# A gated cross-attention and expert block: who makes the low halves of the probabilities, and when GpSimd adds the output bias to x

## The chip, the cores and the metric

The kernel runs on one core of one Trainium2 chip. Its five engines have a queue each and run at the same time: TensorE (PE; its weight loads have a lane of their own in the trace, PEld), VectorE (DVE), ScalarE (ACT), GpSimd (POOL) and SyncE (SP), which here only starts the transfers. They order each other by semaphores that the code waits on. The metric is the device time of one execution in microseconds (us), as the median of several runs.

## The reference, cut to what matters

For each of 32 rows (256 positions of 256 numbers) the block adds a gated cross-attention with a small two-layer net, and then a gated top-2-of-8 expert layer:

```python
q = (layernorm(x) @ Wq + bq); k = (y @ Wk + bk); v = (y @ Wv + bv)       # 16 heads of 16, 77 keys
out = softmax(q k^T / 4) v                                               # per head
x = x + tanh(g_xattn) * (relu(out @ W1 + b1) @ W2 + b2)
p = softmax(max(layernorm(x) @ gate_W + gate_b, 1e-4))
w = max(p, 0.1) on the two largest p, 0 elsewhere, divided by its sum
x = x + tanh(g_ffn) * sum_e w_e * (layernorm(x) @ expert_W[e] + expert_b[e]) / 2
```

## The kernel before, in words

Products that need more than one 16-bit pass are made of halves: a number is kept as a high half and a low half (number minus high half), and a product is three passes, low by high, high by low and high by high. So nearly every operand has an instruction that makes the high half (often on ScalarE) and one that subtracts it (on VectorE or GpSimd). The attention's exponentials come in eight groups of two heads: ScalarE makes `p_f` (32 bits) and `p_hi` (16 bits) of each group (L568, L569), and `p_lo = p_f - p_hi` (77x512) is made by GpSimd (`POOL_LOW`, L380) for groups 1, 3, 4, 5, 6 and by VectorE (`VECTOR_LOW`, L1213) for 0, 2, 7. TensorE's `attend` of a group (first line L825) waits for that group's `p_lo`.

The 32 rows run through a pipeline written out by hand. In step s every engine does, in an order fixed in its `step` function, parts of up to four rows: the front of row b = s (transposes of x and y, keys, values, queries, scores for the maximum), the middle of row m = s-1 (scores, exponentials, attention, the two-layer net, second norm), the gate and experts of row e = s-2, and the last experts of row f = s-3. Each engine works off its own list, and waits where a semaphore asks for it.

What the change touches, in the order of a step:

- `second_norm` (VectorE, L1335): `xn` of the row's two halves t = 0, 1 from `x1`, mean and `rstd`. GpSimd makes `rstd` by a power (L368), first for t = 0, then for t = 1. TensorE transposes `xn` right after (`second_norm_transposes`, L966), then transposes the next row's `xn` (`transposes_x`, L763). ScalarE copies the second norm's transposes (`x2T_hi`, L638), VectorE subtracts (`x2T_lo`, L1340), and TensorE's transposes of y (L790) wait for that.
- `x_with_bias` (GpSimd, L373): `xb = x + bias` of row n = s+1, 128x512, issued behind the second `rstd`. It waits for `x1_done` of an earlier row alone. Behind it on GpSimd stand the two additions of scaled experts (`bias_sum`, L412 and L414), and then the first `p_lo` of the next step.
- On VectorE, at a step's start: `p_lo` of group 0, the first three operations of the gate (`graw`, `gm`, `gshift`, L1357 to L1363), a second `p_lo`, then the gate's comparison of pairs (`gdiff`, `gbeat`, `gcount`, L1367 to L1372), the bias of keys and values (`kv`, L1243), `gsum`, `gfloor` (L1377), the bias of queries (`q`), `gw`, `q_hi` (L1255). TensorE's `high_transposes` (L871) need `q_hi`.
- `expert_biases` (TensorE, L844): two products of 256 columns into one bank, back to back; `bias_copy` (ScalarE, L561) reads both.

The functions that the diff touches, and what calls them:

Of the kernel before, what the change touches and what calls it, by code (L numbers as in the profile page):

```python
# [24 lines left out]
P = 128  # L25
B, N, D = 32, 256, 256
# [6 lines left out]
T = N // P  # L33
# [13 lines left out]
EARLY = 7 + 5  # L47
CONSTS = EARLY + 1 + 8
PARTS = 4
POOL_LOW = (1, 3, 4, 5, 6)  # L50
VECTOR_LOW = (0, 2, 7)
FIRST_LOW = 7
QUAD = 32
SCALED = (2, 3)
# [8 lines left out]
def gated_block(nc, x, y, g_xattn, g_ffn, Wq, bq, Wk, bk, Wv, bv, W1, b1, W2, b2,  # L63
# [5 lines left out]
    with ExitStack() as ctx:  # L69
        def sb(name, shape, dt=F32):  # L70
            return ctx.enter_context(nc.sbuf_tensor(name, shape, dt))
# [4 lines left out]
        def sem(name):  # L76
            return ctx.enter_context(nc.semaphore(name))
# [15 lines left out]
        eb_stack = sb("eb_stack", [3 * QUAD, D], F32R)  # L93
# [63 lines left out]
        combT = sb("combT", [3 * QUAD, N], F32R)  # L157
# [51 lines left out]
        oT_in_psum, oT_hi_done, oT_lo_done = sem("oT_in_psum"), sem("oT_hi_done"), sem("oT_lo_done")  # L209
# [4 lines left out]
        ve2_done, rstd2_done, xn2_done = sem("ve2_done"), sem("rstd2_done"), sem("xn2_done")  # L214
# [6 lines left out]
        combT_in_psum, combT_done = sem("combT_in_psum"), sem("combT_done")  # L221
        bias_in_psum, bias_copied, acc_done = sem("bias_in_psum"), sem("bias_copied"), sem("acc_done")
# [7 lines left out]
        def at_least(eng, semaphore, value):  # L230

            if value > 0:
                eng.wait_ge(semaphore, value)
# [6 lines left out]
        def row(pair, u, d):  # L240

            return pair + (u + d) // 2, (u + d) % 2, 2 * pair + u + d
# [6 lines left out]
        def rows_to(count):  # L249

            return min(count, B)
# [16 lines left out]
        def has(s, d):  # L268
            return 0 <= s + d < B
# [60 lines left out]
        def _(pool):  # L330
# [39 lines left out]
            def x_with_bias(b, u):  # L370

                at_least(pool, x1_done, 2 * (b - 2))
                pool.tensor_tensor(xb[:, b % 3], x_sb[:, u], b2g_rows[:].unsqueeze(1).to_broadcast([P, T, D]),  # L373
                                   ALU.add).then_inc(xb_done, 1)

# [78 lines left out]
            def step(pair, u, s):  # L454
# [8 lines left out]
                if has(s, -1):  # L463
                    for g in POOL_LOW:
                        p_low(m, g)
# [31 lines left out]
        def _(act):  # L497
# [54 lines left out]

            def combT_copy(b):
                act.wait_ge(combT_in_psum, b + 1)
                at_least(act, bias_in_psum, b)
                act.activation(combT[:], G_COMB[0:3 * QUAD, 0:N], ACT.Copy).then_inc(combT_done, 1)

            def bias_copy(b, u):
                act.wait_ge(bias_in_psum, b + 1)
                at_least(act, acc_done, b - 1)  # L560
                act.activation(bias_sum[:, u].rearrange("p t d -> p (t d)"), G_BIAS[:], ACT.Copy).then_inc(bias_copied, 1)  # L561

# [165 lines left out]
        def _(pe):  # L728
# [8 lines left out]
            def stack_constants():  # L737
                pe.wait_ge(consts_ready, CONSTS)
# [68 lines left out]
            def attend(b, u, g):  # L807
# [4 lines left out]
                if b == 0 and g == FIRST_LOW:  # L812
                    pe.wait_ge(p_lo_pool, len(POOL_LOW) + 1)
                elif g in VECTOR_LOW:
                    pe.wait_ge(p_lo_vector, len(VECTOR_LOW) * b + VECTOR_LOW.index(g) + (0 if b else 1))
                else:
                    pe.wait_ge(p_lo_pool, len(POOL_LOW) * b + POOL_LOW.index(g) + (2 if b else 1))
                r, half = g % RING, g // 4
# [17 lines left out]
                                      comb_stack[:, t].rearrange("p c e -> p (c e)"), ident32[:])  # L836
                mm.then_inc(combT_in_psum, 1)

            def expert_biases(b):

                pe.wait_ge(combT_done, b + 1)
                at_least(pe, oT_lo_done, rows_to(b + 2))
                for t in range(T):
                    mm = pe.matmul(G_BIAS[:, t * D:(t + 1) * D], combT[:, t * P:(t + 1) * P], eb_stack[:],  # L844
                                   start=True, stop=True)
                mm.then_inc(bias_in_psum, 1)

            def keys_values(b):
                pe.wait_ge(yT_lo_done, b + 1)
# [26 lines left out]
            def scores_for_max(b, i):  # L876

                t, c = divmod(i, len(MAX_CHUNKS))
                if i == 0:
                    pe.wait_ge(qhT_done, b + 1)  # L880
                    pe.wait_ge(k_block_done, 2 * b + 1)
                if i == 1:
                    pe.wait_ge(k_block_done, 2 * b + 2)
                if i < 2:
                    at_least(pe, o_done, 4 * b - 2 + 2 * i)
                else:
                    pe.wait_ge(max_taken, 6 * b + i - 1)
                at = 0
                for h, n in MAX_CHUNKS[c]:
                    mm = pe.matmul(S[i % 2][:, at * M:(at + n) * M], qhT[:, h // PAIRS, t * P:(t + 1) * P],  # L890
                                   k_block[:, h:h + n, :], start=True, stop=True)
                    at += n
                mm.then_inc(max_scores, 1)
# [95 lines left out]
            def step(pair, u, s):  # L989

                _, _, b = row(pair, u, 0)
                _, mu, m = row(pair, u, -1)
                _, eu, e = row(pair, u, -2)
                _, fu, f = row(pair, u, -3)
                front, mid, first, last = has(s, 0), has(s, -1), has(s, -2), has(s, -3)
# [53 lines left out]
                if s == B + 1:  # L1049
                    experts(e, eu, 1, s - 2)  # L1050
                    combT_transposes(e, eu)
                    experts(e, eu, 2, s - 2)
                    expert_biases(e)
                    experts(e, eu, 3, s - 2)
                    experts(e, eu, 4, s - 2)
                    experts(e, eu, 5, s - 2)
# [5 lines left out]
                    scores_for_max(b, 1)  # L1062
                if first and s <= B:
                    experts(e, eu, 1, s - 2)
                    expert_biases(e)
                if front:
                    scores_for_max(b, 2)
                if s == 0:
                    stack_constants()
                if front:  # L1070
# [33 lines left out]
        def _(dve):  # L1104
# [105 lines left out]
            def p_low(b, g):  # L1210
                r = g % RING
                dve.wait_ge(exps_done, 16 * b + 2 * g + 2)
                dve.tensor_tensor(p_lo[:, r].rearrange("m h n -> m (h n)"), p_f[:, r, :],  # L1213
                                  p_hi[:, r].rearrange("m h n -> m (h n)"), ALU.subtract).then_inc(p_lo_vector, 1)
# [24 lines left out]
            def kv_with_bias(b):  # L1239
                dve.wait_ge(kv_in_psum, b + 1)  # L1240
                at_least(dve, k_lo_done, b)
                at_least(dve, v_split, 2 * b)
                dve.tensor_tensor(kv[:], G_KV[0:M, :], bkv_rows[:], ALU.add).then_inc(kv_done, 1)  # L1243
# [147 lines left out]
            def step(pair, u, s):  # L1391

                _, _, b = row(pair, u, 0)
                _, mu, m = row(pair, u, -1)
                e_pair, eu, e = row(pair, u, -2)
                f_pair, fu, f = row(pair, u, -3)
                n_pair, nu, n = row(pair, u, 1)
                front, mid, first, last = has(s, 0), has(s, -1), has(s, -2), has(s, -3)
# [19 lines left out]
                if s == 1:  # L1418
                    second_layer_low()
                if mid:  # L1420
                    p_low(m, 2)
                if first:
                    gate(e, eu, 4)
                    gate(e, eu, 5)
                    gate(e, eu, 6)
                if front:
                    kv_with_bias(b)
                if s == 1:
                    first_layer_low()
                if first:  # L1430
# [133 lines left out]
```

## Time and profile before

| | |
|---|---|
| median of 3 runs | 962.02 us (961.08 to 963.27) |
| the profiled execution | 961.05 us |
| its span, from first to last instruction | 959.2 us |
| TensorE busy | 924.1 us (96%) |
| VectorE busy | 835.9 us (87%) |
| ScalarE busy | 721.3 us (75%) |
| GpSimd busy | 633.1 us (66%) |

Of the span, the first steps and the last ones run with engines that wait for weights or have no row left; from about 97 us to about 912 us each step is the same. A share near 100% there doesn't say that no time is lost: an instruction that is drawn out by a wait counts as busy from its start to its end. The chain that ended last lies on TensorE for 87% of the span.

### The profile page before, as it was taken

Reading aid. Unit: us, or ns where it says so; the run is one execution under the profiler, and the core shown is the slowest. Engines: PE = TensorE matmul, PEld = TensorE weight load, DVE = VectorE, ACT = ScalarE, POOL = GpSimd, SP = SyncE. Lnnn points to the kernel's source line nnn. Section 1 sums busy time; section 2 is a strip of 40 time slices with the busy share of each in tenths; the row PEclk is TensorE's granted clock in tenths of the full one; section 3 lists DMA queues with packets and bytes.
Section 4 is the critical chain, followed back from the end, with each engine's and each line's share of the span. In section 5 each row is a group of like instructions: output and inputs, shape, how many; then the busy total and the mean of one; then the engine's idle time right before and its main releaser. Section 6 shows DMA issues by size and latency. Waiting matters only on the chain.

```text
span 959.2 us, 26133 instructions
## 1 busy us (share of the span) xinstructions
PE 924.1 (96%) x9410; PEld 671.2 (70%) x9410; DVE 835.9 (87%) x2108; ACT 721.3 (75%) x1517; POOL 633.1 (66%) x793
## 2 busy tenths in 40 slices
PE   4779999999999999999999999999999999999997
PEld 2557777777777777777777777777777777777763
DVE  5776989988998988999898899889889988988876
ACT  4856878877787877778787778778777878877661
POOL 5635776667677666767766766766676676667643
PEclk8578999999999999999999999999999999999999
DMA  6000000000000000000000000000000000000000
GB/s 205 29 15 1 26 27 15 26 26 23 16 26 26 15 26 26 18 22 26 15 26 26 26 13 26 27 15 26 26 25 13 27 26 15 26 13 13 13 13 23
DMA packets 17615, 24.61 MB, mean 26 GB/s; under 512 B 2814, under 2 KB 9168, under 8 KB 17488
## 3 DMA queue, kind: packets, MB, share of 16 engines
q1 hardware_dynamic: 17488, 22.94, 7.6%
q8 instruction: 77, 1.26, 0.5%
q14 instruction: 50, 0.41, 0.1%
HBM read 14.54 MB, written 8.39 MB: 24 GB/s over the span
## 4 chain that ended last, share of the span: by engine, by line
PE 87%; POOL 4%; issue 4%; DVE 3%; ACT 1%; POOLq 0%; DVEq 0%; ACTq 0%
PE e L754 31%; PE g L754 19%; PE t L939 8%; PE t L803 6%; PE s L890 4%; PE g L956 3%; PE s L826 2%; PE s L827 2%; PE s L825 2%; PE g L966 2%; PE g L763 1%; PE g L901 1%; PE g L790 1%; PE t L924 1%; POOL p_lo L380 1%
## 5 line engine op out<-in xcount | busy, mean ns | idle before, releaser
L380 POOL TENSOR_TENSOR p_lo<-p_f,p_hi 77x512 f16<-77x512 f32 x161 | 188.2, 1184 | 90.0 <-ACT p_hi L569 90.0
L754 PE MATMUL e<-we_hi,x2T_lo 128*128 128x512 f16 x496 | 189.1, 381 | 0.0
L754 PE MATMUL e<-we_lo,x2T_hi 128*128 128x512 f16 x496 | 188.8, 381 | 0.0
L754 PE MATMUL e<-we_hi,x2T_hi 128*128 128x512 f16 x496 | 188.8, 381 | 0.0
L568 ACT ACTIVATE p_f<-t 77x512 f32<-77x512 f32 x256 | 153.1, 598 | 17.0 <-PE t L803 13.5
L569 ACT ACTIVATE p_hi<-t 77x512 f16<-77x512 f32 x256 | 153.0, 598 | 0.0
L1230 DVE SCALAR_TENSOR_TENSOR acc<-e,comb,acc 128x256 f32<-128x256 f32 x307 | 146.1, 476 | 4.1 <-PE e L754 0.8
L1280 DVE TENSOR_REDUCE row_max<-s 128x6 f32<-128x462 f32 (+1 forms) x192 | 107.8, 576 | 6.2 <-PE s L890 4.3
L365 POOL TENSOR_TENSOR ve<-mv,ln_eps 128x1 f32<-128x1 f32 x64 | 14.7, 229 | 142.8 <-DVE mv L1331 142.8
L825 PE MATMUL s<-v_hi,p_lo 77*128 77x17 f16 x1024 | 98.1, 172 | 5.4 <-POOL p_lo L380 5.3
L825 PEld LDWEIGHTS s<-v_hi,p_lo 77*128 77x128 f16 x1024 | 84.1, 97 | 25.5 <-issue 10.4
L647 ACT ACTIVATE scaled<-e,comb 128x256 f32<-128x256 f32 x126 | 56.4, 475 | 59.2 <-PE e L754 59.2
L434 POOL TENSOR_TENSOR k_block<-own_head,khT 128x616 f16<-128x616 f16 x64 | 93.8, 1467 | 4.3 <-ACT khT L599 4.3
L827 PE MATMUL s<-v_hi,p_hi 77*128 77x17 f16 x1024 | 96.3, 170 | 0.0
L826 PE MATMUL s<-v_lo,p_hi 77*128 77x17 f16 x1024 | 96.3, 171 | 0.0
L803 PE MATMUL t<-qsT,kz 128*77 128x256 f16 x512 | 91.9, 283 | 2.0 <-ACT p_hi L569 2.0
L754 PEld LDWEIGHTS e<-we_hi,x2T_hi 128*128 128x128 f16 x496 | 48.5, 98 | 59.3 <-issue 1.1
L826 PEld LDWEIGHTS s<-v_lo,p_hi 77*128 77x128 f16 x1024 | 82.7, 97 | 7.7 <-issue 0.3
L827 PEld LDWEIGHTS s<-v_hi,p_hi 77*128 77x128 f16 x1024 | 81.6, 96 | 0.0
L616 ACT ACTIVATE h_hi<-g,b_scaled 128x256 fp32r<-128x256 f32 x128 | 60.9, 476 | 22.2 <-PE g L754 22.2
L939 PE MATMUL t<-w_hi,h_lo 128*128 128x256 f32 x256 | 75.3, 294 | 0.5 <-DVE h_lo L1313 0.4
L1335 DVE TENSOR_SCALAR xn<-x,mv,rstd 128x256 f32<-128x256 f32 x64 | 54.6, 852 | 22.7 <-POOL rstd L368 22.7
(195 smaller groups left out, 2910.6 us busy)
## 6 DMA issues: line engine op xcount, KB each, us to landing
x_sb<-in_x SPq DMA_DIRECT2D x32, 256.0 KB, 2.6
out<-acc SPq DMA_DIRECT2D x31, 256.0 KB, 2.0
we_f<-in_L_ffn_expert_W SPq DMA_DIRECT2D x2, 1024.0 KB, 10.2
y_sb<-in_ctx SPq DMA_DIRECT2D x32, 57.8 KB
w_f<-in_L_xattn_W SPq DMA_DIRECT2D x2, 512.0 KB, 7.2
wq_f<-in_L_xattn_Wq SPq DMA_DIRECT2D x1, 256.0 KB, 4.3
out<-acc SPq DMA_DIRECT2D x2, 128.0 KB, 1.7
wkv_f<-in_L_xattn_Wk SPq DMA_DIRECT2D x1, 192.0 KB, 2.8
```

The lines of the kernel that those rows point to most:

```text
L380: pool.tensor_tensor(p_lo[:, r].rearrange("m h n -> m (h n)"), p_f[:, r, :], p_hi[:, r].rearrange("m h n -> m (h n)"), ALU.subtract).then_ ...
L434: pool.tensor_tensor(k_block[:, c * PAIRS:(c + 1) * PAIRS, :], own_head[:], khT[:, c, :].unsqueeze(1).to_broadcast([P, PAIRS, M]), ALU.mul ...
L568: act.activation(p_f[:, r, :], TT[g % 2][0:M, :], ACT.Exp, scale=SCALE).then_inc(exps_done, 1)
L569: act.activation(p_hi[:, r].rearrange("m h n -> m (h n)"), TT[g % 2][0:M, :], ACT.Exp, scale=SCALE).then_inc(exps_done, 1)
L754: mm = pe.matmul(out_ap, a, c, start=(first and i == 0), stop=(last and i == n - 1))
L803: mm = pe.matmul(TT[g % 2][0:M, e * N:(e + 1) * N], kz[:, g, e, :], qsT[:, g, :], start=True, stop=True)
L825: pe.matmul(dst, lo, v_hi[:, u, h, :], start=True, stop=False)
L826: pe.matmul(dst, hi, v_lo[:, u, h, :], start=False, stop=False)
L827: mm = pe.matmul(dst, hi, v_hi[:, u, h, :], start=False, stop=True)
L939: mm = pe.matmul(T_DOWN[t][:, 0:D], a[:, c, rows], w[:, c, :], start=(c == 0 and i == 0), stop=(c == HC - 1 and i == 2))
L1230: dve.scalar_tensor_tensor(out=acc[:, u, t, :], in0=BANK[product_banks(r)[i]][:, j * D:(j + 1) * D], scalar=comb[:, u, t, 2 * c + j:2 * c ...
L1280: dve.tensor_reduce(row_max[:, t, h:h + n], S[i % 2][:, 0:n * M].rearrange("p (h m) -> p h m", h=n), AX.X, ALU.max).then_inc(max_taken, 1)
```

## The change

```diff
-POOL_LOW = (1, 3, 4, 5, 6)
-VECTOR_LOW = (0, 2, 7)
+POOL_LOW = (2, 3, 4, 5, 6)
+VECTOR_LOW = (0, 1, 7)
...
                 at_least(pool, x1_done, 2 * (b - 2))
+                at_least(pool, xn2_done, 2 * (b - 1))
                 pool.tensor_tensor(xb[:, b % 3], x_sb[:, u], b2g_rows[:].unsqueeze(1).to_broadcast([P, T, D]),
...
-                at_least(act, bias_in_psum, b)
+                at_least(act, bias_in_psum, 2 * b)
...
-                act.wait_ge(bias_in_psum, b + 1)
+                act.wait_ge(bias_in_psum, 2 * b + 2)
...
-            def expert_biases(b):
-
-                pe.wait_ge(combT_done, b + 1)
-                at_least(pe, oT_lo_done, rows_to(b + 2))
-                for t in range(T):
-                    mm = pe.matmul(G_BIAS[:, t * D:(t + 1) * D], combT[:, t * P:(t + 1) * P], eb_stack[:],
-                                   start=True, stop=True)
-                mm.then_inc(bias_in_psum, 1)
+            def expert_biases(b, t):
+
+                if t == 0:
+                    pe.wait_ge(combT_done, b + 1)
+                    at_least(pe, oT_lo_done, rows_to(b + 2))
+                pe.matmul(G_BIAS[:, t * D:(t + 1) * D], combT[:, t * P:(t + 1) * P], eb_stack[:],
+                          start=True, stop=True).then_inc(bias_in_psum, 1)
...
                 if first and s <= B:
                     experts(e, eu, 1, s - 2)
-                    expert_biases(e)
+                    expert_biases(e, 0)
                 if front:
                     scores_for_max(b, 2)
+                if first and s <= B:
+                    expert_biases(e, 1)
...
                 if mid:
-                    p_low(m, 2)
+                    p_low(m, 1)
+                if front:
+                    kv_with_bias(b)
                 if first:
                     gate(e, eu, 4)
                     gate(e, eu, 5)
                     gate(e, eu, 6)
-                if front:
-                    kv_with_bias(b)
```

Four things: GpSimd's `xb` waits for both halves of the second norm of the row in the middle; group 1's `p_lo` goes to VectorE and group 2's to GpSimd; VectorE's `kv` moves ahead of `gdiff`; and the second product of the experts' biases is issued behind the third product of scores for the maximum.

On GpSimd, at a step's end, this stands before (in brackets the semaphores that an instruction waits for):

```order
L365 TENSOR_TENSOR ve<-mv,ln_eps 128x1 [waits mv2_done]
L368 TENSOR_TENSOR rstd<-ve,minus_half 128x1 [waits xn2_done,ve2_done]
L373 TENSOR_TENSOR xb<-x_sb,b2g_rows 128x512 [waits x1_done]
L412 TENSOR_TENSOR bias_sum<-bias_sum,scaled 128x512 [waits expert_scaled,bias_copied]
L414 TENSOR_TENSOR bias_sum<-bias_sum,scaled 128x512 [waits scaled_added]
L380 TENSOR_TENSOR p_lo<-p_f,p_hi 77x512 [waits exps_done] x5
```

and this with the change:

```order
L365 TENSOR_TENSOR ve<-mv,ln_eps 128x1 [waits mv2_done]
L368 TENSOR_TENSOR rstd<-ve,minus_half 128x1 [waits xn2_done,ve2_done]
L374 TENSOR_TENSOR xb<-x_sb,b2g_rows 128x512 [waits xn2_done,x1_done]
L413 TENSOR_TENSOR bias_sum<-bias_sum,scaled 128x512 [waits expert_scaled,bias_copied]
L415 TENSOR_TENSOR bias_sum<-bias_sum,scaled 128x512 [waits scaled_added]
L381 TENSOR_TENSOR p_lo<-p_f,p_hi 77x512 [waits exps_done] x5
```

The order is the same; `xb` has one more semaphore, and the five `p_lo` are those of groups 2 to 6 where they were of 1 and 3 to 6.

On VectorE, at a step's start (the two `p_lo` rows are of groups 0 and 2 here), this stands before:

```order
L1213 TENSOR_TENSOR p_lo<-p_f,p_hi 77x512 [waits exps_done]
L1357 SCALAR_TENSOR_TENSOR graw<-g,w_unscale,gb_rows 128x2x8 [waits gate_op,gate_in_psum]
L1361 TENSOR_REDUCE gm<-graw 128x2 [waits gate_op]
L1363 SCALAR_TENSOR_TENSOR gshift<-graw,gm 128x16 [waits gate_op]
L1213 TENSOR_TENSOR p_lo<-p_f,p_hi 77x512 [waits exps_done]
L1367 TENSOR_TENSOR gdiff<-gshift 128x128 [waits gate_op]
L1370 TENSOR_TENSOR gbeat<-gdiff,beat_from 128x128 [waits gate_op]
L1372 TENSOR_REDUCE gcount<-gbeat 128x16 [waits gate_op]
L1243 TENSOR_TENSOR kv<-g,bkv_rows 77x512 [waits v_split,k_lo_done,kv_in_psum]
L1375 TENSOR_REDUCE gsum<-gexp 128x2 [waits gate_op,gate_exp]
```

and this with the change (the second `p_lo` is now of group 1):

```order
L1216 TENSOR_TENSOR p_lo<-p_f,p_hi 77x512 [waits exps_done]
L1360 SCALAR_TENSOR_TENSOR graw<-g,w_unscale,gb_rows 128x2x8 [waits gate_op,gate_in_psum]
L1364 TENSOR_REDUCE gm<-graw 128x2 [waits gate_op]
L1366 SCALAR_TENSOR_TENSOR gshift<-graw,gm 128x16 [waits gate_op]
L1216 TENSOR_TENSOR p_lo<-p_f,p_hi 77x512 [waits exps_done]
L1246 TENSOR_TENSOR kv<-g,bkv_rows 77x512 [waits v_split,k_lo_done,kv_in_psum]
L1370 TENSOR_TENSOR gdiff<-gshift 128x128 [waits gate_op]
L1373 TENSOR_TENSOR gbeat<-gdiff,beat_from 128x128 [waits gate_op]
L1375 TENSOR_REDUCE gcount<-gbeat 128x16 [waits gate_op]
L1378 TENSOR_REDUCE gsum<-gexp 128x2 [waits gate_op,gate_exp]
```

Only `kv` has moved, up by three rows.

## Rows read from the trace of the kernel before

**Rows 1.** Busy time by stretch: from:to, length, each engine's busy time, TensorE's clock.

```profile
97.00:912.00 815.00, 814.57 (x8524) 596.87 (x8523) 735.28 (x1880) 641.76 (x1358) 562.46 (x692) 1.00 0.07 22
65.20:75.50 10.30, 9.89 (x83) 7.54 (x82) 6.48 (x17) 6.49 (x16) 3.45 (x3) 0.50 0.09 33
```

**Rows 2.** Waits of the whole span: who for whom, us in total, times, longest.

```profile
PEld g L966 <- DVE xn L1335: 10.3, 31, 1.8
```

**Rows 3.** Instructions in time, transposes of step 17: start, length, [idle before].

```profile
518.18 0.83 PE L966 MATMUL g<-ident,xn 128*128 128x128 f32 x4
518.85 0.60 PE L763 MATMUL g<-ident,xn 128*128 128x128 f32 x4
...
518.57 0.20 PEld L966 LDWEIGHTS g<-ident,xn 128*128 128x128 f32 x2 [0.24 <-DVE xn L1335]
```

**Rows 4.** Instructions in time, second norm, same step, with GpSimd and ScalarE.

```profile
516.08 0.38 DVE L1335 TENSOR_SCALAR xn<-x,mv,rstd 128x256 f32<-128x256 f32 x1
517.10 1.27 POOL L373 TENSOR_TENSOR xb<-x_sb,b2g_rows 128x512 f32<-128x512 f32 x1
517.16 1.35 DVE L1335 TENSOR_SCALAR xn<-x,mv,rstd 128x256 f32<-128x256 f32 x1 [0.71 <-POOL rstd L368]
518.47 0.48 ACT L647 ACTIVATE scaled<-e,comb 128x256 f32<-128x256 f32 x1
519.09 1.27 POOL L412 TENSOR_TENSOR bias_sum<-bias_sum,scaled 128x512 f32<-128x512 f32 x1 [0.72 <-ACT scaled L647]
```

**Rows 5.** Instructions in time: two `scaled` in a row; then x2T, transposes of y.

```profile
511.95 0.84 ACT L647 ACTIVATE scaled<-e,comb 128x256 f32<-128x256 f32 x2
...
519.05 0.60 ACT L638 ACTIVATE x2T_hi<-g 128x512 f16<-128x512 f32 x1
519.68 0.69 DVE L1340 TENSOR_TENSOR x2T_lo<-g,x2T_hi 128x512 f16<-128x512 f32 x1 [0.25 <-ACT x2T_hi L638]
520.49 0.17 PEld L790 LDWEIGHTS g<-ident,y_sb 77*96 77x96 f32 x2 [0.45 <-issue]
```

**Rows 6.** Instructions in time, start of step 18: gate, low halves, the attention of group 1.

```profile
520.44 1.27 POOL L414 TENSOR_TENSOR bias_sum<-bias_sum,scaled 128x512 f32<-128x512 f32 x1
521.55 0.70 DVE L1213 TENSOR_TENSOR p_lo<-p_f,p_hi 77x512 f16<-77x512 f32 x1
522.33 1.17 POOL L380 TENSOR_TENSOR p_lo<-p_f,p_hi 77x512 f16<-77x512 f32 x1 [0.62 <-ACT p_hi L569]
522.64 0.88 DVE L1363 SCALAR_TENSOR_TENSOR gshift<-graw,gm 128x16 f32<-128x16 f32 x1
523.45 0.68 DVE L1213 TENSOR_TENSOR p_lo<-p_f,p_hi 77x512 f16<-77x512 f32 x1
523.68 0.10 PEld L825 LDWEIGHTS s<-v_hi,p_lo 77*128 77x128 f16 x1
```

**Rows 7.** Instructions in time, step 33: `gshift` of the last row, with GpSimd idle.

```profile
942.43 0.17 DVE L1363 SCALAR_TENSOR_TENSOR gshift<-graw,gm 128x16 f32<-128x16 f32 x1
```

**Rows 8.** Instructions in time, step 18 further on: GpSimd, VectorE, TensorE.

```profile
525.14 2.28 POOL L380 TENSOR_TENSOR p_lo<-p_f,p_hi 77x512 f16<-77x512 f32 x2 [1.65 <-ACT p_hi L569]
...
525.67 0.66 DVE L1377 SCALAR_TENSOR_TENSOR gfloor<-gsum,gexp 128x16 f32<-128x16 f32 x1
527.37 0.41 DVE L1255 CAST q_hi<-q 128x512 f16<-128x512 f32 x1
...
528.33 0.28 PE L871 MATMUL g<-ident,q_hi 128*128 128x128 f16 x2
```

**Rows 9.** Instructions in time, step 32, where keys and values are no longer made.

```profile
917.20 1.55 POOL L380 TENSOR_TENSOR p_lo<-p_f,p_hi 77x512 f16<-77x512 f32 x1 [0.22 <-ACT p_hi L569]
...
917.76 1.13 DVE L1370 TENSOR_TENSOR gbeat<-gdiff,beat_from 128x128 f32<-128x128 f32 x1
```

**Rows 10.** Instructions in time, step 1: the second norm's transposes of t = 1.

```profile
64.42 0.44 PE L966 MATMUL g<-ident,xn 128*128 128x128 f32 x2 [1.55 <-DVE xn L1335]
```

**Rows 11.** Instructions in time: weight loads of the experts' biases.

```profile
506.58 0.39 PEld L844 LDWEIGHTS g<-eb_stack,combT 96*128 96x128 f32 x2
```

More of the change, by code:

```diff
@@ L1064, in step @@
                     experts(e, eu, 1, s - 2)
-                    expert_biases(e)
+                    expert_biases(e, 0)
                 if front:
                     scores_for_max(b, 2)
+                if first and s <= B:
+                    expert_biases(e, 1)
                 if s == 0:
```

## The prediction

> **What bounds the kernel now.** I read busy time by stretch first, because it says which engine leaves no room. From 97 us to 912 us TensorE is busy for 814.57 of 815.00 us at the full granted clock of 1.00, VectorE for 90% of it, ScalarE for 79%, GpSimd for 69% [rows 1]. So an edit pays here only if it shortens TensorE's own list, and no edit takes a column from it. What is left are stalls hidden inside "busy": an instruction that waits is drawn out. I looked for them in the waits, and then by comparing equal instructions in the order of time. The waits name one on this change's path: TensorE's weight loads of L966 wait for VectorE's `xn`, 31 times, 10.3 us in all [rows 2]. In the order of time, four transposes of the second norm take 0.83 us, and the four of the first norm right behind them, of the same shape, 0.60 us; the third weight load was idle 0.24 us before it [rows 3]. So TensorE loses 0.23 us there in each full step.
>
> Why `xn` is late stands on the two engines beside it [rows 4]. `xn` of t = 0 takes 0.38 us. That of t = 1 takes 1.35 us and ends at 518.51, right behind GpSimd's `xb`, which began 0.06 us before it and ends at 518.37. The same instruction on the same shape is 0.97 us longer while GpSimd works. VectorE's `gshift` shows it again: 0.88 us, ended with GpSimd's `p_lo` (522.33 + 1.17 = 523.50), against 0.17 us where GpSimd has nothing to do [rows 6, 7]. In these pairs one engine waits until the other's instruction is over.
>
> **`xb` waits for the second norm.** With it `xn` of t = 1 runs alone: 517.16 + 0.38 = 517.54. TensorE wants it two transposes after 518.18, so the 0.23 us are gone. `xb` starts at about 517.6 and ends at 518.9. Behind it on GpSimd stand the two `bias_sum`; the first starts at 519.09 today because ScalarE's `scaled` ends at 518.95, so the delayed `xb` still ends before that and moves neither them nor the first `p_lo` [rows 4]. SP's load of a later x waits for `xb` too and goes 0.5 us later; that row's statistics are taken most of a step afterwards.
>
> What is late next? TensorE's transposes of y wait for `x2T_lo`, which ends at 520.37, and their weight load comes 0.12 us later at 520.49; before it stands ScalarE's `x2T_hi`, which starts 0.04 us after the transposes end at 519.01 [rows 3, 5]. The transposes would end at 518.78. ScalarE is in `scaled` then, begun at 518.47; of two `scaled` in a row the second begins 0.36 us after the first (0.84 - 0.48), so `x2T_hi` can begin at 518.83, and the whole chain moves up by 0.22 us [rows 4, 5]. If ScalarE had to finish `scaled` first (518.95) it would move up by 0.10 us. I take 0.22, since that is what two neighbours on ScalarE show.
>
> **Group 1's `p_lo` goes to VectorE.** This can cost. TensorE's first weight load for group 1 comes at 523.68 without any wait, so with 0.22 us gained it comes at 523.46 [rows 6]. GpSimd is free from 521.71 (520.44 + 1.27), and its next `p_lo` is now group 2's, whose exponentials come two ScalarE instructions after group 1's, which GpSimd took up at 522.33. So `gshift`, issued at 522.64, has no GpSimd instruction beside it and takes 0.17 us: 522.64 + 0.17 = 522.81 [rows 6, 7]. The first `p_lo` in front of it doesn't move up: it ends at 522.25, 0.54 us behind the `bias_sum` that ends at 521.71, and `bias_sum` stays where it is. The second `p_lo` ends at 524.13 today, 0.61 us after `gshift` (523.52); so it would end at 523.42. TensorE sees a VectorE result 0.06 us later at `xn` (518.51 to 518.57) and 0.12 us later at the transposes of y [rows 3 to 5]. That makes 523.48 to 523.54 against 523.46: a stall of 0.02 to 0.08 us. Bounds: below, 0; above, all of the 0.22. I take 0.04, nearer to the wait for a single semaphore, as here.
>
> Group 2's `p_lo` on GpSimd can't start before VectorE's `p_lo` ends at 523.42; even at 1.17 us it ends at 524.6, and TensorE's attention of group 2 stands behind all products of the queries. It costs nothing.
>
> **`kv` ahead of `gdiff`.** Nothing on TensorE's path asks for it: `high_transposes` come at 528.33 [rows 8]. The three comparisons now fall beside GpSimd's group 2. They are covered by the next thing that holds VectorE up anyway: `gfloor` is 0.66 us today and ends at 526.33, right behind the first of two `p_lo` of GpSimd (525.14 + 1.14) [rows 8]. As long as `gfloor` is issued before that, everything behind it stays. Price 0 with that cover; without it, the slower rival below.
>
> **The split biases.** The two weight loads take 0.39 us together [rows 11], 0.20 us each. Today the second lies beside the first product of 256 columns, afterwards beside a product of 308 columns. Between -0.03 and +0.06 us a step, an estimate from the difference in cover; I take 0. ScalarE's `bias_copy` comes some 0.15 us later, in front of an idle stretch.
>
> **The sum.** `xb` is issued beside a second norm in steps 1 to 30. In steps 2 to 30: 29 x (0.22 - 0.04) = 5.2 us. In step 1 TensorE has nothing else and was idle 1.55 us before that load [rows 10], so the whole 1.35 - 0.38 = 0.97 us shows. Steps 31 to 34 have no `xb`; there only the `p_lo` change places, and I leave 0.5 us either way for them. Together 6.2 us off the profiled execution's 961.05 us (span 959.2 us and 1.85 us around it): 954.9 us. The median of the runs shown, 962.02 us, lies 1.0 us above the profiled one; from there the forecast is 955.8 us. Its own range: with no stall at group 1 and the split at its best 8 us off, with 0.08 us of stall and the split at its worst 3.3 us off, so 954.0 to 958.7 us.
>
> **Rivals.**
>
> Given back in full. If the first `p_lo` on VectorE is held a little longer than it is today, or TensorE needs 0.25 us to see it, the attention of group 1 eats the 0.22 us each step; only step 1 remains: 961.0 us. For it: the margin I work out there is a few hundredths, and negative. Against it: two observed delays both leave most of the gain.
>
> Given back in half, because ScalarE finishes `scaled` first: 29 x 0.10 + 0.97 = 3.9 us, so 958.1 us. Against it stands the pair with 0.36 us between starts.
>
> Slower. `gbeat` in step 32 took 1.13 us and ended at 918.89, 0.14 us behind GpSimd's `p_lo` (917.20 + 1.55) [rows 9]: it is held as `gshift` is. In the changed order it is issued after group 2's `p_lo` and `gdiff`: GpSimd gets going at 523.42 and ends at about 524.6, `gdiff` 0.14 us later, so `gbeat` is issued near 524.77. Group 3's `p_lo` on GpSimd is issued at 525.14 - 0.22 = 524.92 [rows 8]. If `gbeat` comes after that, it waits one more `p_lo`, 1.15 us, and with it `gfloor`, `q` and `q_hi`, which ends at 527.78 today, 0.55 us before TensorE wants it at 528.33 [rows 8]. A stall of 1.15 - 0.55 = 0.60 us in 30 steps is 18 us against 6 gained: 973.8 us. It decides at 0.15 us, the margin between 524.77 and 524.92. The Trainium skill speaks for this rival (SBUF — State Buffer, "Who interferes with whom"): a VectorE instruction with two SBUF inputs contends with a GpSimd instruction that reads SBUF, and whichever is issued first keeps the shared ports to its end. By that rule the issue order decides, and `gbeat` has two SBUF inputs; the trace agrees where both can be seen, `gbeat` 1.13 us in step 32, and no row here shows the new neighbours.
>
> Faster. From 65.2 to 75.5 us, right behind the 1.55 us of idling in step 1, TensorE had a granted clock of 0.50 [rows 1, 10], its lower level. If 0.58 us of idling doesn't bring that fall about, up to half of 10.3 us comes back: 962.02 - 6.2 - 5.1 = 950.7 us. Against it: other waits of step 2 lie in that stretch, so less than 5.1 is likely.
>
> **How the numbers follow.** Forecast 0.50, half given back 0.14, faster 0.12, given back in full 0.11, slower 0.13. A difference under 0.2% (1.9 us) can't be told from none. Faster takes the forecast, the half and the clock: 0.76; same 0.11; slower 0.13. The range leaves out the slower rival and little else: 950.0 to 963.0 us.
>
> **What would show it.** Right: `xn` of t = 1 near 0.38 us, four transposes of L966 in 0.60 us, `gshift` near 0.17 us, a step of about 0.2 us less. At group 1's weight load a wait for `p_lo` of VectorE of under 0.1 us shows the second step right, one of 0.2 us or more shows it wrong. `gbeat` near 1.2 us and TensorE waiting for `q_hi` show the slower rival. What would make the prediction wrong is a VectorE or GpSimd instruction that gets a new neighbour I have not listed, and holds up a result that TensorE takes at once.

## The result: slower, and the profile after

The changed kernel takes 988.47 us (median of 4 runs, 987.75 to 989.42), the kernel before 961.55 us beside it (4 runs, 959.89 to 963.27): a ratio of 1.0279, 95% interval 1.0264 to 1.0293. The forecast was 955.8 us. The profiled execution has a span of 987.2 us, 28.0 us more than before.

The groups of instructions show which ones changed (line, engine, operation, tiles, count | busy us, mean ns of one | idle before). First of the kernel before:

```profile
L434 POOL TENSOR_TENSOR k_block<-own_head,khT 128x616 f16<-128x616 f16 x64 | 93.8, 1467 | 4.3 <-ACT khT L599 4.3
...
L1213 DVE TENSOR_TENSOR p_lo<-p_f,p_hi 77x512 f16<-77x512 f32 x95 | 69.0, 726 | 2.8 <-ACT p_hi L569 2.7
...
L1370 DVE TENSOR_TENSOR gbeat<-gdiff,beat_from 128x128 f32<-128x128 f32 x32 | 10.2, 318 | 1.1
```

and of the changed one:

```profile
L1216 DVE TENSOR_TENSOR p_lo<-p_f,p_hi 77x512 f16<-77x512 f32 x95 | 106.8, 1124 | 2.2 <-ACT p_hi L570 2.2
...
L435 POOL TENSOR_TENSOR k_block<-own_head,khT 128x616 f16<-128x616 f16 x64 | 80.8, 1264 | 4.8 <-ACT khT L600 4.8
...
L1373 DVE TENSOR_TENSOR gbeat<-gdiff,beat_from 128x128 f32<-128x128 f32 x32 | 34.9, 1090 | 1.1
```

On the same shapes VectorE's `p_lo` and `gbeat` became longer and GpSimd's `k_block` shorter. TensorE's waits say which of them costs (us in total, times, longest):

```profile
PE s L826 <- DVE p_lo L1216: 26.2, 30, 1.0
...
PEld s L826 <- DVE p_lo L1216: 29.2, 30, 1.2
...
PEld g L966 <- DVE xn L1338: 2.1, 2, 1.2
```

The wait for `xn` has nearly gone, as forecast (2.1 us, 2 times; 10.3 us, 31 times, in [rows 2]). In its place TensorE's attention waits 30 times for a `p_lo` of VectorE, 0.97 us each. A step, from its first transpose of L764 (L763 before) to the next one's, grew from 28.12 to 29.10 us (medians of 27 steps).

Now in the order of time (start, length, [idle before]). At the end of step 17 (beside [rows 3] and [rows 4]):

```profile
531.68 0.41 DVE L1338 TENSOR_SCALAR xn<-x,mv,rstd 128x256 f32<-128x256 f32 x1 [0.71 <-POOL rstd L368]
...
532.70 0.60 PE L966 MATMUL g<-ident,xn 128*128 128x128 f32 x4
533.24 0.63 PE L764 MATMUL g<-ident,xn 128*128 128x128 f32 x4
```

`xn` of t = 1 takes 0.41 us where it took 1.35, and the four transposes 0.60 us where they took 0.83. At the start of step 18 (beside [rows 6]):

```profile
537.16 0.17 DVE L1366 SCALAR_TENSOR_TENSOR gshift<-graw,gm 128x16 f32<-128x16 f32 x1
537.25 0.68 DVE L1216 TENSOR_TENSOR p_lo<-p_f,p_hi 77x512 f16<-77x512 f32 x1
537.85 0.68 DVE L1246 TENSOR_TENSOR kv<-g,bkv_rows 77x512 f32<-77x512 f32 x1
538.46 0.28 DVE L1370 TENSOR_TENSOR gdiff<-gshift 128x128 f32<-128x128 f32 x1
538.77 1.14 DVE L1373 TENSOR_TENSOR gbeat<-gdiff,beat_from 128x128 f32<-128x128 f32 x1
...
537.66 2.10 POOL L381 TENSOR_TENSOR p_lo<-p_f,p_hi 77x512 f16<-77x512 f32 x1 [1.44 <-ACT p_hi L570]
```

`gshift` is free, as forecast. But GpSimd's `p_lo` of group 2 takes 2.10 us and ends at 539.76. In the traces here a `p_lo` of GpSimd that had to wait ends 1.01 to 1.04 us after the VectorE instruction that it waited for (in [rows 9] at 918.75, `gdiff` there at 917.73). 1.03 us before 539.76 is 538.73, the end of `gdiff`: it was kept out through `p_lo` of group 1, `kv` and `gdiff`. Then `gbeat` is kept out in its turn. Seven microseconds later this is what it comes to:

```profile
541.49 0.59 DVE L1383 SCALAR_TENSOR_TENSOR gw<-gcount,gfloor 128x16 f32<-128x16 f32 x1
...
544.38 1.96 DVE L1216 TENSOR_TENSOR p_lo<-p_f,p_hi 77x512 f16<-77x512 f32 x1
...
543.40 1.17 POOL L381 TENSOR_TENSOR p_lo<-p_f,p_hi 77x512 f16<-77x512 f32 x1
544.53 1.26 POOL L435 TENSOR_TENSOR k_block<-own_head,khT 128x616 f16<-128x616 f16 x1
545.75 0.70 POOL L402 TENSOR_TENSOR comb_stack<-comb,zeros 128x32 fp32r<-128x32 f32 x1
...
543.80 0.29 ACT L600 ACTIVATE khT<-g 128x154 f16<-128x154 f16 x1
...
546.39 0.18 PE L826 MATMUL s<-v_hi,p_lo 77*128 77x17 f16 x1 [0.87 <-DVE p_lo L1216]
```

The same place of the kernel before:

```profile
529.75 0.74 DVE L1213 TENSOR_TENSOR p_lo<-p_f,p_hi 77x512 f16<-77x512 f32 x1
...
528.77 1.17 POOL L380 TENSOR_TENSOR p_lo<-p_f,p_hi 77x512 f16<-77x512 f32 x1
529.90 1.70 POOL L434 TENSOR_TENSOR k_block<-own_head,khT 128x616 f16<-128x616 f16 x1
...
529.50 0.29 ACT L599 ACTIVATE khT<-g 128x154 f16<-128x154 f16 x1
```

In both, VectorE's `p_lo` of group 7 is issued 0.19 us before GpSimd's `p_lo` of group 6 ends (544.57 - 544.38; 529.94 - 529.75), and both it and `k_block` want to go on from there. Before, VectorE went first (its `p_lo` ends at 530.49, `k_block` is held to 531.60). Now `k_block` goes first (to 545.79) and `p_lo` ends at 546.34; TensorE, which wants it at once, stands still. One difference leads from there to the cause: `khT`, for which `k_block` waits, ended 0.11 us before `k_block` was issued (529.90 - 529.79), and now ends 0.44 us before (544.53 - 544.09).

### The profile page after: what moved, and what is told of

Same layout as the page of the kernel before. It is cut to its first block, busy times and chain, and to the rows that moved or that the text cites. A ratio compares the mean times of both kernels' runs of the same rounds, so it can differ in the third digit from the quotient of the medians.

```text
span 987.2 us, 26162 instructions
## 1 busy us (share of the span) xinstructions
PE 926.6 (94%) x9410; PEld 675.3 (68%) x9410; DVE 846.2 (86%) x2108; ACT 716.9 (73%) x1517; POOL 668.1 (68%) x793
## 4 chain that ended last, share of the span: by engine, by line
PE 55%; DVE 27%; issue 11%; ACT 4%; POOL 1%; DVEq 0%; ACTq 0%; POOLq 0%
PE e L755 20%; DVE p_lo L1216 10%; PE g L755 10%; PE t L939 9%; PE s L890 3%; DVE gbeat L1373 3%; DVE acc L1233 3%; PE g L956 3%; ACT p_f L569 2%; PE g L764 2%; DVE kv L1246 2%; DVE gw L1383 2%; PE g L901 1%; PE g L966 1%; PE s L826 1%
## 5 line engine op out<-in xcount | busy, mean ns | idle before, releaser
L381 POOL TENSOR_TENSOR p_lo<-p_f,p_hi 77x512 f16<-77x512 f32 x161 | 220.6, 1399 | 59.0 <-ACT p_hi L570 59.0
L826 PE MATMUL s<-v_hi,p_lo 77*128 77x17 f16 x1024 | 101.4, 173 | 30.5 <-DVE p_lo L1216 26.2
L1216 DVE TENSOR_TENSOR p_lo<-p_f,p_hi 77x512 f16<-77x512 f32 x95 | 106.8, 1124 | 2.2 <-ACT p_hi L570 2.2
L828 PE MATMUL s<-v_hi,p_hi 77*128 77x17 f16 x1024 | 99.2, 171 | 0.0
L827 PE MATMUL s<-v_lo,p_hi 77*128 77x17 f16 x1024 | 99.1, 171 | 0.0
L435 POOL TENSOR_TENSOR k_block<-own_head,khT 128x616 f16<-128x616 f16 x64 | 80.8, 1264 | 4.8 <-ACT khT L600 4.8
L607 ACT ACTIVATE oT_hi<-g 128x512 f16<-128x512 f32 x32 | 19.1, 597 | 87.8 <-PE g L901 87.8
```

Source lines behind the costliest of these rows:

```text
L381: pool.tensor_tensor(p_lo[:, r].rearrange("m h n -> m (h n)"), p_f[:, r, :], p_hi[:, r].rearrange("m h n -> m (h n)"), ALU.subtract).then_ ...
L826: pe.matmul(dst, lo, v_hi[:, u, h, :], start=True, stop=False)
L827: pe.matmul(dst, hi, v_lo[:, u, h, :], start=False, stop=False)
L828: mm = pe.matmul(dst, hi, v_hi[:, u, h, :], start=False, stop=True)
```

## The experiments

The first theory, written down ahead of the first four runs: GpSimd's list is late since `p_lo` of group 2 was kept out; so `k_block` is ready early, takes the place of `p_lo` of group 7, and TensorE waits. The rivals: the wait of `xb` costs; the place of `kv` costs by itself; or there are several losses.

**The wait of `xb` alone**, in the kernel before:

```diff
+                at_least(pool, xn2_done, 2 * (b - 1))
```

> The kernel before with one edit: GpSimd's xb waits for both halves of the second norm. Theory (the loss sits at the boundary between GpSimd's p_lo of group 6 and k_block, and comes from GpSimd's list being late behind VectorE's new order at a step's start): this edit does not touch that place, so it gives what the recorded sum gave for it, 29 x 0.22 + 0.97 = 7.4 us, or 954 to 956 us. Rival A (the wait itself makes GpSimd late and costs the loss): over 980 us. Rival B (the gain of the second norm is lost elsewhere on TensorE's path): 960 to 962 us.

952.87 us, ratio 0.9909 (0.9895 to 0.9924). Rivals A and B fall. A step takes 27.90 us, 0.22 less, exactly the forecast term. The whole is 9.5 us, 2 us more than the expected 7.4. The two profiled executions lie 8.4 us apart, and 1.9 us of it come ahead of step 3 (which starts at 94.90 us, before at 96.80), where the sum has 0.97 + 0.22 = 1.2 us. In step 2 the granted clock was 0.97, against 0.50 in [rows 1] (columns: stretch, length, busy us of PE, PEld, DVE, ACT, POOL, granted clock, DMA share, GB/s):

```profile
65.20:75.50 10.30, 7.97 (x134) 6.54 (x134) 8.95 (x21) 9.71 (x22) 6.58 (x6) 0.97 0.12 33
```

That the wait brings this clock is not shown: of other kernels with it, the changed one had 0.59 in this stretch and the next one below 0.61.

**The changed kernel with `kv` back behind the gate's pairs:**

```diff
                     p_low(m, 1)
-                if front:
-                    kv_with_bias(b)
                 if first:
                     gate(e, eu, 4)
                     gate(e, eu, 5)
                     gate(e, eu, 6)
+                if front:
+                    kv_with_bias(b)
```

> The changed kernel with kv put back behind gdiff, gbeat and gcount. Theory: GpSimd's p_lo of group 2 is then held only by VectorE's p_lo of group 1 and gdiff (0.28 us), not by kv as well (0.68 us), so GpSimd's list is no longer late when k_block could start, VectorE's p_lo of group 7 takes 0.7 us again, and the time is 955 to 958 us. Rival A (the exchange of groups 1 and 2 or the wait of xb is what costs, kv is innocent): 985 us or more. Rival C (the place of gbeat: it was the recorded slower rival): gbeat then comes earlier, and the time falls, but with p_lo of group 7 still near 1.95 us.

953.15 us, ratio 0.9911 (0.9896 to 0.9926): everything is back, and the time lies 2 us below the expected 955 to 958 us.

```profile
519.24 0.68 DVE L1216 TENSOR_TENSOR p_lo<-p_f,p_hi 77x512 f16<-77x512 f32 x1
519.84 0.28 DVE L1370 TENSOR_TENSOR gdiff<-gshift 128x128 f32<-128x128 f32 x1
520.16 1.14 DVE L1373 TENSOR_TENSOR gbeat<-gdiff,beat_from 128x128 f32<-128x128 f32 x1
...
519.66 1.49 POOL L381 TENSOR_TENSOR p_lo<-p_f,p_hi 77x512 f16<-77x512 f32 x1 [1.45 <-ACT p_hi L570]
...
525.79 0.29 ACT L600 ACTIVATE khT<-g 128x154 f16<-128x154 f16 x1
...
526.04 0.74 DVE L1216 TENSOR_TENSOR p_lo<-p_f,p_hi 77x512 f16<-77x512 f32 x1
...
526.19 1.70 POOL L435 TENSOR_TENSOR k_block<-own_head,khT 128x616 f16<-128x616 f16 x1
```

`p_lo` of group 2 is held by `p_lo` of group 1 and `gdiff` but not by `kv`, `khT` ends 0.11 us before `k_block`, and `p_lo` of group 7 takes 0.74 us. `gbeat` takes 1.14 us just as in the changed kernel, and that costs nothing: rival C, my recorded slower rival, is not the cause.

**`kv` moved ahead of `gdiff` in the kernel before:**

```diff
+                if front:
+                    kv_with_bias(b)
                 if first:
                     gate(e, eu, 4)
...
-                if front:
-                    kv_with_bias(b)
```

> The kernel before with one edit: kv ahead of gdiff. There p_lo of group 2 on VectorE stands in front of kv, and GpSimd's p_lo of group 1 is over before; GpSimd's next, of group 3, comes 2.3 us later. Theory: nothing of GpSimd's is held by kv, so the time is that of the kernel before within 2 us (960 to 963 us). Rival (kv ahead of the gate is itself the cost, since the gate's pairs and what hangs on them come later): 975 us or more.

960.92 us, ratio 0.9991 (0.9976 to 1.0005). The place of `kv` alone costs nothing.

**`k_block` held back until `p_lo` of group 7 is done**, in the changed kernel:

```diff
                 pool.wait_ge(khT_done, b + 1)
+                if c == 0 and b > 1:
+                    at_least(pool, p_lo_vector, 3 * (b - 1) + 2)
```

> The changed kernel with one wait more: GpSimd's first k_block waits until VectorE's p_lo of group 7 is done. Theory: the whole loss of a step is the k_block that gets the shared port ahead of this p_lo; with it out of the way p_lo of group 7 takes about 0.7 us, TensorE's gap of 1.04 us in front of its group is gone, and 28 steps x 1.0 us come back: 957 to 961 us. Rival (GpSimd's late list costs in other places too, such as comb_stack, q or k_lo): 970 to 985 us, with a new wait on TensorE elsewhere.

970.18 us, ratio 1.0089 (1.0062 to 1.0116). Half of the loss comes back, the theory's 957 to 961 us don't; the rival's range held. `p_lo` of group 7 takes 0.74 us, but TensorE now waits for `k_block`:

```profile
PE s L892 <- POOL k_block L437: 11.3, 31, 1.8
```

That wait was my own doing in part (`k_block` starts only when `p_lo` is over), so the next runs ask more finely. They put two theories on what passes the port on (I call port what the two engines share in these pairs): H1, an instruction that ends passes it to the next of its own engine if that is ready; H2, who asks first gets it.

**`k_block` made ready late, but not held:** it waits for the `acc` in front of `p_lo` of group 7.

```diff
                 pool.wait_ge(khT_done, b + 1)
+                if c == 0 and b >= 3:
+                    at_least(pool, expert_added, 2 * len(ADDED) * (b - 3) + 2 * ADDED.index(6) + 2)
```

> The changed kernel with one wait more: GpSimd's first k_block waits for VectorE's acc of the seventh product (the one in front of p_lo of group 7), which ends 0.11 us before GpSimd's p_lo of group 6 does. k_block could start then when it starts now, so the wait alone costs GpSimd nothing; only the time at which k_block is ready changes, from 0.44 us before its issue to none. Theory H1 (at its end an instruction passes the port on to the next of its own engine if that one is already ready, else to the other engine): p_lo of group 7 now gets it, takes about 0.74 us, k_block about 1.70 us as before the change, and the time is 960 to 965 us. Rival H2 (something else decides, such as the time at which VectorE asks): p_lo of group 7 stays at 1.95 us and the time at 986 to 990 us.

963.17 us, ratio 1.0011 (1.0000 to 1.0022), inside H1's range and 23 us away from H2's.

```profile
532.38 0.73 DVE L1218 TENSOR_TENSOR p_lo<-p_f,p_hi 77x512 f16<-77x512 f32 x1
...
531.40 1.17 POOL L381 TENSOR_TENSOR p_lo<-p_f,p_hi 77x512 f16<-77x512 f32 x1
532.60 1.64 POOL L437 TENSOR_TENSOR k_block<-own_head,khT 128x616 f16<-128x616 f16 x1
```

`k_block` is issued 0.03 us after `p_lo` of group 6 ends (532.57), and VectorE goes first. Since VectorE had asked before that, an order of asking would give the same; the next run tells the two apart. This run also splits the loss. A step takes 28.25 us: 0.34 us more than the 27.91 us with `kv` behind the gate, and `k_block` ends 0.34 us later in the step (13.00, 12.66 us). TensorE falls back by 0.25 us at an expert's product that waits for VectorE's `acc` (28 such waits of weight loads, one with `kv` behind the gate), and by 0.09 us more at the scores that wait for `k_block`. The other 0.85 us of the changed kernel's step (about 25 of the 35 us between 988.47 and 953.15) hang on the order at this one boundary.

**VectorE asks earlier:** `p_lo` of group 7 in front of that `acc`.

```diff
+                if mid and m > 0:
+                    p_low(m, 7)
                 if last:
                     add_expert(f_pair, f, fu, 6, 1, s - 3)
...
-                if mid and m > 0:
-                    p_low(m, 7)
```

> The changed kernel with VectorE's p_lo of group 7 one place earlier, in front of the acc that it follows now, so that it asks for the port some 0.6 us before GpSimd's p_lo of group 6 ends, not 0.19 us. H1 (GpSimd's ready k_block keeps the port, however long VectorE has waited): p_lo of group 7 ends where it ends now, after k_block, and the acc behind it is 1.9 us late; 986 to 996 us. H2 (who asks first gets it): it ends 0.55 us after p_lo of group 6, k_block takes 1.70 us, and the time is 955 to 966 us.

990.96 us, ratio 1.0300 (1.0280 to 1.0319).

```profile
545.89 2.40 DVE L1216 TENSOR_TENSOR p_lo<-p_f,p_hi 77x512 f16<-77x512 f32 x1
...
546.50 1.25 POOL L435 TENSOR_TENSOR k_block<-own_head,khT 128x616 f16<-128x616 f16 x1
```

VectorE's instruction was issued 0.61 us before `k_block`, 0.16 us before `khT` ended (546.05), and still ended 0.54 us after `k_block` (548.29, 547.75). The Trainium skill (SBUF — State Buffer, "Who interferes with whom") says that whichever instruction issues first gets the shared pair; by that rule VectorE would have gone first here. The measurement decides: it didn't, and H2 falls.

**Groups exchanged and `kv` moved, without the wait of `xb`**, in the kernel before:

```diff
-POOL_LOW = (1, 3, 4, 5, 6)
-VECTOR_LOW = (0, 2, 7)
+POOL_LOW = (2, 3, 4, 5, 6)
+VECTOR_LOW = (0, 1, 7)
...
-                    p_low(m, 2)
+                    p_low(m, 1)
+                if front:
+                    kv_with_bias(b)
...
-                if front:
-                    kv_with_bias(b)
```

> The kernel before with two edits: groups 1 and 2 exchanged, and kv ahead of gdiff; xb does not wait. Theory (these two together are the whole loss of 1.2 us a step against the same kernel with kv behind the gate's pairs): 960.9 + 28 x 1.19 = 994 us, within 4 us, with p_lo of group 7 near 1.95 us. Rival (the wait of xb is needed for it, since it moves the second norm and so GpSimd's list against VectorE's): 958 to 964 us.

961.00 us, ratio 0.9993 (0.9980 to 1.0006). Here my theory fell: two of the edits are not enough. The trace shows what the third one does:

```profile
523.66 0.68 DVE L1213 TENSOR_TENSOR p_lo<-p_f,p_hi 77x512 f16<-77x512 f32 x1
524.35 0.69 DVE L1243 TENSOR_TENSOR kv<-g,bkv_rows 77x512 f32<-77x512 f32 x1
524.96 0.56 DVE L1367 TENSOR_TENSOR gdiff<-gshift 128x128 f32<-128x128 f32 x1
...
524.21 1.16 POOL L380 TENSOR_TENSOR p_lo<-p_f,p_hi 77x512 f16<-77x512 f32 x1 [1.58 <-ACT p_hi L569]
```

`kv` starts 0.01 us after `p_lo` of group 1 ends (524.34), not 0.08 us before it, as in the changed kernel (537.85 against 537.93). GpSimd comes in at the end of `p_lo`, and it is `gdiff` that is held (0.56 us). With the wait of `xb`, TensorE, and the keys and values that it makes for `kv`, come 0.2 us earlier against VectorE's two `p_lo`, which still stand behind `bias_sum`: in a step's own time `p_lo` of group 1 moved from 3.89 to 4.01 us, the end of TensorE's last product for `kv` from 4.55 to 4.46 us, and `kv`, which began 0.04 us after that product, only from 4.59 to 4.62 us. So `kv` is there without a gap. This run leaves out the split biases too, but they are not the third edit: in the run with the wait of `xb` alone, without them, that product ends at 4.46 us and the second `bias_sum` at 2.98 us, as in the changed kernel (4.46, 2.99). The next runs test the gap.

**`kv` between `gdiff` and `gbeat`**, in the changed kernel:

```diff
-                if front:
-                    kv_with_bias(b)
                 if first:
                     gate(e, eu, 4)
+                if front:
+                    kv_with_bias(b)
+                if first:
                     gate(e, eu, 5)
```

> The changed kernel with kv one place later: p_lo of group 1, gdiff, kv, gbeat, gcount. kv takes one input from SBUF and one from PSUM. Theory R (VectorE keeps the shared port through instructions that it issues back to back, whatever their inputs, and gives it up at the first gap of its own): gdiff and kv follow without a gap, so GpSimd's p_lo of group 2 comes in only after kv, ends about 2.1 us after it was issued, p_lo of group 7 takes 1.95 us, and the time is 984 to 990 us as with kv in front. Rival P (only an instruction with two SBUF inputs holds GpSimd, so the port is free at the end of gdiff): p_lo of group 2 takes about 1.49 us, as with kv behind the gate's pairs, and the time is 952 to 956 us.

953.09 us, ratio 0.9907 (0.9889 to 0.9925). Theory R falls; rival P's numbers come true.

```profile
518.91 0.28 DVE L1370 TENSOR_TENSOR gdiff<-gshift 128x128 f32<-128x128 f32 x1
519.11 0.68 DVE L1246 TENSOR_TENSOR kv<-g,bkv_rows 77x512 f32<-77x512 f32 x1
519.71 0.65 DVE L1373 TENSOR_TENSOR gbeat<-gdiff,beat_from 128x128 f32<-128x128 f32 x1
...
518.72 1.50 POOL L381 TENSOR_TENSOR p_lo<-p_f,p_hi 77x512 f16<-77x512 f32 x1 [1.44 <-ACT p_hi L570]
```

`kv` follows `gdiff` without a gap, and GpSimd still comes in at the end of `gdiff` (520.22 - 1.03 = 519.19). What differs from the changed kernel is what stands behind `kv`: here `gbeat`, which needs the result of `gdiff`; there `gdiff`, which had been ready since `gshift`.

**A gap ahead of `kv`**, in the changed kernel: it waits for the `p_lo` in front of it on its own engine.

```diff
                 dve.wait_ge(kv_in_psum, b + 1)
+                if b > 1:
+                    dve.wait_ge(p_lo_vector, 3 * (b - 1) + 1)
```

> The changed kernel with one wait more: VectorE's kv waits for the p_lo of group 1 in front of it. The two run one after the other anyway; the wait only takes away their overlap of 0.08 us at the boundary, so that VectorE has nothing issued when its p_lo of group 1 ends. Theory (VectorE keeps the shared port into kv and on to gdiff because kv is already issued when p_lo of group 1 ends; with xb unchanged kv came 0.02 us after that end, and GpSimd got in): GpSimd's p_lo of group 2 starts at the end of group 1's and ends some 1.3 us after its issue, not 2.1; everything behind it is on time, and the time is 952 to 956 us. Rival (kv's place ahead of gdiff is what costs, whatever the gap): 985 us or more.

955.72 us, ratio 0.9941 (0.9923 to 0.9959). A wait that delays `kv` by some 0.16 us takes 33 us off the time:

```profile
520.46 0.68 DVE L1216 TENSOR_TENSOR p_lo<-p_f,p_hi 77x512 f16<-77x512 f32 x1
521.23 0.69 DVE L1248 TENSOR_TENSOR kv<-g,bkv_rows 77x512 f32<-77x512 f32 x1
521.83 0.47 DVE L1372 TENSOR_TENSOR gdiff<-gshift 128x128 f32<-128x128 f32 x1
...
520.87 1.29 POOL L381 TENSOR_TENSOR p_lo<-p_f,p_hi 77x512 f16<-77x512 f32 x1 [1.44 <-ACT p_hi L570]
```

**The gap one place later:** `gdiff` waits for `kv`.

```diff
+                if first and front:
+                    dve.wait_ge(kv_done, b + 1)
                 if first:
                     gate(e, eu, 4)
```

> The changed kernel with the gap one place later: gdiff waits for the kv in front of it, so p_lo of group 1 and kv still follow without a gap, and gdiff comes some 0.03 us after kv's end. Theory K (kv, though it needs only one input from SBUF, holds the port when it follows an instruction that held it): GpSimd's p_lo of group 2 starts at kv's end and takes 1.85 to 1.95 us; gdiff and gbeat then each wait for a p_lo of GpSimd; 980 us or more. Theory L (kv does not hold it; VectorE kept it for gdiff, which was ready behind kv, and a gdiff that is not ready gives it up): p_lo of group 2 starts at the end of group 1's, takes about 1.3 us, gdiff about 0.5 us, and the time is 952 to 957 us.

955.61 us, ratio 0.9939 (0.9919 to 0.9960): theory L, and K falls.

```profile
518.42 0.68 DVE L1216 TENSOR_TENSOR p_lo<-p_f,p_hi 77x512 f16<-77x512 f32 x1
519.02 0.68 DVE L1246 TENSOR_TENSOR kv<-g,bkv_rows 77x512 f32<-77x512 f32 x1
519.74 0.54 DVE L1370 TENSOR_TENSOR gdiff<-gshift 128x128 f32<-128x128 f32 x1
...
518.83 1.29 POOL L381 TENSOR_TENSOR p_lo<-p_f,p_hi 77x512 f16<-77x512 f32 x1 [1.44 <-ACT p_hi L570]
```

`kv` overlaps the end of `p_lo` by 0.08 us as in the changed kernel, yet GpSimd comes in at that end and finishes 1.29 us after its issue, not 2.10. So `kv` by itself does not hold the port; what the two runs leave is that VectorE kept it past `kv` for a `gdiff` that was ready.

**Groups exchanged back** in the changed kernel: `xb` waits, `kv` ahead of `gdiff`, biases split.

```diff
-POOL_LOW = (2, 3, 4, 5, 6)
-VECTOR_LOW = (0, 1, 7)
+POOL_LOW = (1, 3, 4, 5, 6)
+VECTOR_LOW = (0, 2, 7)
...
-                    p_low(m, 1)
+                    p_low(m, 2)
```

> The changed kernel with groups 1 and 2 exchanged back: xb waits, kv stands ahead of gdiff, the biases are split. Group 2's p_lo on VectorE then stands in front of kv, and GpSimd's list has nothing ready there until group 3. Theory (the loss needs all three: xb's wait, the exchange and kv's move): 952 to 956 us. Rival (xb's wait and kv's move are enough): 985 us or more.

955.30 us, ratio 0.9940 (0.9917 to 0.9963). So the loss needs all three edits: `xb`'s wait or `kv`'s move alone, and any two of the three, gave 0.9909 to 0.9993 of the kernel before (the exchange alone was not run). The last three runs lie some 2 us above the 953 us of `kv` behind the gate. In the last one every step takes 27.97 us, 0.06 us more, and `k_block` ends 0.05 us later in it. In the first two, two steps in the middle took 28.7 to 28.8 us in place of 27.9, and the traces show the same boundary there without any edit to it: VectorE's `comb` was issued 0.02 us behind GpSimd's `p_lo` of group 6, not 0.07 us ahead of it, and was held to that one's end (1.16 us in place of 0.23). `p_lo` of group 7 was issued only 0.86 us after that end, `k_block` went first, and the step lost 0.8 us. Why `comb` came late in these two steps is open.

No kernel here beats the wait of `xb` alone (0.9909) by more than the intervals; it beats both the kernel before and the changed one.

## Why the prediction was wrong, step by step

- The bound and the stall at L966: right. `xn` 0.41 us, transposes 0.60 us, and the wait of `xb` alone is worth 0.22 us a step and 9.5 us in all.
- Group 1 on VectorE: right. `gshift` takes 0.17 us; the `p_lo` ends at 537.93, TensorE's first weight load of group 1 stands at 537.99, right behind the load in front of it. The 30 waits for VectorE's `p_lo` are all but a few those of group 7.
- Group 2 on GpSimd, "even at 1.17 us it ends at 524.6 [...] It costs nothing": this step failed. I let it start when VectorE's `p_lo` ends. It started 0.80 us later, when `gdiff` ended. Its own consumer was in no hurry, as I said; but I did not carry the delay down GpSimd's list. `p_lo` of group 4 ends 0.34 us later in the step than with `kv` behind the gate (8.81, 8.47 us), `gw` with it (it ends 0.03 us after that `p_lo` in both), then `comb`, `acc`, `p_lo` of group 7 on VectorE, and `p_lo` of group 6 on GpSimd. So `khT` was ready early at that boundary, `k_block` went first, and TensorE stood still 0.87 us in 28 steps for a `p_lo` of 1.95 us.
- "`kv` ahead of `gdiff`", "Price 0 with that cover": the same failure seen from VectorE. I looked at what `kv` delays behind it on VectorE and not at whom the pair `p_lo`, `gdiff` around it keeps out. The cover that I named (`gfloor`) was not the last thing on that path; `gw` behind it was.
- The slower rival: the right sign, another mechanism. `gbeat` was held behind GpSimd as it says, and TensorE did not wait for `q_hi`. With `kv` behind the gate `gbeat` is held as long and the time is 953.15 us. The sentence that came true is the last one on what would make it wrong: a new neighbour, `k_block` beside `p_lo` of group 7, holding up a result that TensorE takes at once.
- The split biases at 0: not measured alone. Together with the exchange it came to 0.3 us (953.15 against 952.87 us), within the intervals.
- The clock in step 2 ("Faster"): in the changed kernel it stayed low (0.59 from 65.2 to 75.5 us, 0.50 before). With the wait of `xb` alone it was 0.97 there, with `kv` behind the gate 0.61; what decides is open.

## What to carry to other kernels

Where two engines share a port, price an edit by the pairs of neighbours at each boundary and follow the loser down its whole list: here 0.34 us of lateness, harmless to its own consumer, flipped the order at one boundary seven microseconds on and cost 0.85 us more a step. On VectorE a chain of instructions that were ready one behind the other kept GpSimd out here for its whole length, so a dependent instruction (or a wait of under 0.2 us) in it can be worth far more than it costs. And edits that cost nothing one by one are to be tried together before they are summed: no two of these three lost anything.

## What the runs showed of the hardware that was not expected

- VectorE, at the end of an instruction that holds the shared port, kept it where its own next user of it was ready, and GpSimd got it where it was not: kept through `kv` (which took one input from PSUM) to a ready `gdiff`, GpSimd's `p_lo` 2.10 us; given up where `gdiff` was made to wait for `kv`, 1.29 us.
- GpSimd did likewise between `p_lo` of group 6 and `k_block`: kept for a `k_block` whose `khT` had ended 0.44 us before its issue; given up where it had ended 0.11 us before, or where `k_block` came 0.03 us after the end. Step 2 of the traces narrows that: where `khT` had ended 0.18 to 0.19 us before (eight kernels, the one before and the changed one among them), VectorE went first; at 0.20 to 0.27 us (four) `k_block` did. VectorE had been issued 0.37 to 0.46 us before the boundary in all twelve.
- That is no rule for all of GpSimd's boundaries. In the changed kernel `gbeat` got in at the end of `p_lo` of group 2, although the `p_hi` for GpSimd's next `p_lo` had ended 0.37 us before the issue of that one (539.36, 539.73). VectorE's `p_lo` of group 7 got in at the end of `k_block`, although `comb_stack`, next on GpSimd, had its input 2.2 us before its issue (543.55, 545.75), and took 0.70 us for it (0.25 us before the change). What sets these apart is open, and that the chip looks at readiness and not at something that goes with it is a reading of these cases, not shown by itself.
- Asking first did not decide between `p_lo` of group 7 and `k_block`: a `p_lo` issued 0.61 us ahead of `k_block` came after it.
